# First layer of a hybrid network: channels on partitions, split fp32r projections with streamed weights

**Profile.** The page is one execution under the profiler, slowest core; times in us unless marked ns, Lnnn a source line. Parts: engine busy times, 40 slices in busy tenths (PEclk is TensorE's granted clock), DMA queues, the critical chain, the costliest instruction groups (busy, mean ns, idle before and its releaser), DMA issues. The chain is left out here.

```text
span 5598.8 us, 56628 instructions
## 1 busy us (share of the span) xinstructions
PE 4669.0 (83%) x17432; PEld 2893.3 (52%) x17432; DVE 2896.6 (52%) x4672; ACT 1518.0 (27%) x2377; POOL 1030.2 (18%) x927
## 2 busy tenths in 40 slices
PE   3889898999989998899986877777777159999998
PEld 1444454444544554445543544555544147777776
DVE  4555555555565555555553544444444645445553
ACT  0223222222223222222222211111111024444443
POOL 1122222222222222222221000000000112222221
PEclk8899888898889888899886888888887579999999
DMA  5000000000000000000001011101101135545553
GB/s 210 4 19 20 23 19 12 19 19 20 12 20 19 23 20 12 20 19 19 12 15 70 8 45 45 45 31 41 45 37 47 36 101 145 149 140 157 157 151 83
DMA packets 112506, 292.59 MB, mean 52 GB/s; under 512 B 13608, under 2 KB 15304, under 8 KB 111376
## 3 DMA queue, kind: packets, MB, share of 16 engines
q1 hardware_dynamic: 93424, 240.44, 12.5%
q0 software_dynamic: 18768, 48.26, 4.1%
HBM read 219.44 MB, written 69.21 MB: 52 GB/s over the span
## 5 line engine op out<-in xcount | busy, mean ns | idle before, releaser
L474 PE MATMUL psA<-xn,win 128*128 128x512 f32 x1152 | 565.8, 638 | 0.0
L729 DVE SCALAR_TENSOR_TENSOR cv<-raw,cw,cv 128x512 f32<-128x512 f32 x432 | 373.4, 864 | 308.4 <-ACT cv L619 298.2
L581 PE MATMUL psM<-wc,yT 128*128 128x512 f32 x1024 | 453.3, 596 | 23.0 <-ACT yT L665 23.0
L504 PE MATMUL psX<-win,xn 128*128 128x512 f32 x1024 | 458.2, 601 | 14.1 <-DVE st L834 12.8
L497 PE MATMUL psY<-xdt,ms 128*128 128x64 f32 x2048 | 360.0, 340 | 110.4 <-DVE ms L748 108.5
L497 PEld LDWEIGHTS psY<-xdt,ms 128*128 128x128 f32 x2048 | 337.5, 252 | 220.4 <-DVE ms L748 142.6
L630 ACT ACTIVATE es<-psArg 128x512 f32<-128x512 f32 x256 | 152.9, 597 | 851.4 <-PE psArg L488 654.6
L474 PEld LDWEIGHTS psA<-xn,win 128*128 128x128 f32 x1152 | 224.0, 204 | 243.1 <-issue 237.5
L748 DVE TENSOR_TENSOR ms<-es,gm 128x512 f32<-128x512 f32 x256 | 317.4, 1250 | 36.6 <-PE psY L497 32.0
L581 PEld LDWEIGHTS psM<-wc,yT 128*128 128x128 f32 x1024 | 192.4, 191 | 257.1 <-issue 229.5
L504 PEld LDWEIGHTS psX<-win,xn 128*128 128x128 f32 x1024 | 190.8, 191 | 245.5 <-issue 224.3
(11 more groups left out here) (294 smaller groups left out, 8193.3 us busy)
## 6 DMA issues: line engine op xcount, KB each, us to landing
wdr<-in_w_down SPq DMA_DIRECT2D x176, 512.0 KB, 3.9
wur<-in_w_up SPq DMA_DIRECT2D x32, 682.5 KB, 5.4
rows<-xrow SPq DMA_DIRECT2D x64, 272.0 KB, 2.1
xres<-in_x_tok SPq DMA_DIRECT2D x66, 256.0 KB, 2.7
gx<-in_x_ch SPq DMA_DIRECT2D x8, 2048.0 KB, 14.5
xc<-in_x_ch SPq DMA_DIRECT2D x16, 1024.0 KB, 5.3
tokens<-xres SPq DMA_DIRECT2D x64, 256.0 KB, 2.0
tb<-tokens SPq DMA_DIRECT2D x16, 1024.0 KB, 5.8
```

The lines of the kernel that those rows point to most:

```text
L474: mm = nc.tensor.matmul(bank[:, :], win[:, k, DIN + d * P:DIN + (d + 1) * P], xn[:, p, k, :], start=(k == 0), stop=(k == KC - 1))
L504: mm = nc.tensor.matmul(psX[:, j * 512:(j + 1) * 512], xn[:, p, k, c * P:(c + 1) * P], win[:, k, j * 512:(j + 1) * 512], start=(k == 0), s ...
L581: mm = nc.tensor.matmul(psM[:, :], yT[:, d, :], wc[:, d, :], start=(d == 0), stop=(d == DIN // P - 1))
L729: dveA.inc(nc.vector.scalar_tensor_tensor(cv[:, d % 2], raw[:, d, j:j + BLK], cw[:, d, j:j + 1], cv[:, d % 2], ALU.mult, ALU.add), f"c{x}{d}")
```

**Starting point.**

| | before |
|---|---|
| median of 3 runs | 5610.46 us (5595.26 to 5613.7) |
| the profiled execution, its own time | 5601.08 us |
| span of the profile | 5598.8 us |
| granted TensorE clock, mean | 0.872 |
| busy: PE / DVE / ACT / POOL | 83% / 52% / 27% / 18% |
| HBM read, written | 219.44 MB, 69.21 MB |

**Reference program.**

```python
t = x.reshape(Bb, C, Ltok).transpose(0, 2, 1)                 # tokens, C = 512
xn = (t - mu) * lax.rsqrt(var + EPS) * ln_w + ln_b
zxbcdt = jnp.einsum('blc,dc->bld', xn, in_proj_w)             # z 1024, xBC 1152, dt 16
xBC = silu(depthwise_conv4(xBC) + conv1d_b)
dt = softplus(dt + dt_bias); A = -exp(A_log)
def step(h, inp):                                             # 16 heads, 64 x 64 state each
    h = h * exp(dtt * A) + einsum('bh,bhp,bs->bhps', dtt, xt, Bt)
    y = einsum('bhps,bs->bhp', h, Ct)
y = (ys + D * xh) * silu(z)
y = y * rsqrt(mean(y * y) + EPS) * rms_w
out = relu(bn(conv2d_1x1(y @ out_proj_w.T)))
x = x + out                                                   # then layer 1: attention, experts
```

**Modification.** The first layer is rewritten.

- Projections: xn and the weights are split into a part rounded to fp32r (hi) and a rest (lo), and each product is hi·hi + hi·lo + lo·hi. The split weights (18 tiles of 512 KB: 8 of z, 1 of dt, 9 of xBC) are made in the setup, written to HBM, and read again for each block through a ring of 3 buffers. The output projection has the same three products, with weights that stay in SBUF.
- z and dt have channels on partitions as well; dt is transposed back.
- y is formed with channels on partitions: xdt is the stationary operand and the masked decay matrix the moving one, and the state's part, scaled beforehand by the decay of the token (ce), is summed in the same PSUM banks. The state is 128 x 8 x 128, block-diagonal by pairs of heads. y is no longer transposed.
- The decay argument of 4 heads is one matmul of 51 rows; three of the rows come through HBM.
- The sum of squares is a square on ScalarE, three additions on GpSimd and a small matmul.
- The gate is moved from GpSimd to VectorE; the order of all work is a new table, in which the output of a chunk is made during the next chunk.

The core of the diff:

```diff
-        win = sb("win", [P, KC, 2192])
-        wc = sb("wc", [P, DIN // P, C])
+        wch = sb("wch", [P, NZ, C], F32R)
+        wcl = sb("wcl", [P, NZ, C], F32R)
...
+                    sp.dma_start(wsplit[:, :, 0].rearrange("t p n -> p t n"), winh[:, :, :].bitcast(F32)).then_inc(ws_out, 16)
+                    sp.dma_start(wsplit[:, :, 1].rearrange("t p n -> p t n"), win[:, :, :]).then_inc(ws_out, 16)
...
+        FILL = {(0, "F1"): ["z0"], (0, "F2"): ["z1"], (0, "F3"): ["z2", "z3"], (0, "F4"): ["z4", "z5", "gn"], (0, "F5"): ["z6", "z7", "n0", "n1"],
+                (1, "F1"): ["n2", "n3"], (1, "F2"): ["b0"], (1, "F3"): ["b1", "b2"], (1, "F4"): ["b3", "dt"], (1, "F5"): ["x0", "dT"],
+                (2, "F1"): ["p1", "x1"], (2, "F2"): ["x2"], (2, "F3"): ["cs", "x3"], (2, "F4"): ["x4"], (2, "F5"): ["x5"],
+                (3, "F1"): ["x6"], (3, "F2"): ["t3"], (3, "F3"): ["x7"], (3, "F4"): ["x8"], (3, "F5"): ["xe", "r0", "r1"]}
+        ORDER = ["Oy", "e0", "x", "e1", "Ohi", "gb", "Olo", "a0", "F1", "Oss", "Oout", "a1", "yo", "d0", "F2", "Ores", "a2", "d1", "F3", "a3", "d2", "F4", "d3", "st", "F5"]
...
+                def load_w(k):
+                    sp.dma_start(wt[:, k % RW].rearrange("p a n -> p (a n)").bitcast(F32), wsplit[k].rearrange("p a n -> p (a n)")).then_inc(wt_in[k % RW], 16)
...
-                            mm = nc.tensor.matmul(bank[:, :], win[:, k, DIN + d * P:DIN + (d + 1) * P], xn[:, p, k, :], start=(k == 0), stop=(k == KC - 1))
+                def project(bank, k, turns):
+                    s = k % RW
+                    pe.wait_ge(wt_in[s], 16 * (turns + k // RW + 1))
+                    for i in range(KC):
+                        q = slice(i * P, (i + 1) * P)
+                        nc.tensor.matmul(bank[:, :], wt[:, s, 0, q], xnh[:, i, :], start=(i == 0), stop=False)
+                        nc.tensor.matmul(bank[:, :], wt[:, s, 0, q], xnl[:, i, :], start=False, stop=False)
+                        mm = nc.tensor.matmul(bank[:, :], wt[:, s, 1, q], xnh[:, i, :], start=False, stop=(i == KC - 1))
...
-                    nc.tensor.matmul(psArg[:, :], j, sel[:, g * 512:(g + 1) * 512], start=True, stop=False, skip_group_check=True)
-                    for h in range(4):
-                        mm = nc.tensor.matmul(psArg[:, h * P:(h + 1) * P], sel[:, (4 * g + h) * P:(4 * g + h + 1) * P], i, start=False, stop=True, skip_group_check=True)
+                        mm = nc.tensor.matmul(psArg[:, :], csN[0:51, p, tok], rhsA[0:51, c % 2, g * 512:(g + 1) * 512], start=True, stop=True)
...
-                        mm = nc.tensor.matmul(psY[:, hh * HD:(hh + 1) * HD], ms[:, g % 2, h * P:(h + 1) * P], xdt[:, hh * HD:(hh + 1) * HD], start=True, stop=True)
+                        q, u = hh // 2, hh % 2
+                        mm = nc.tensor.matmul(psY[u * HD:(u + 1) * HD, q * P:(q + 1) * P], xdt[:, hh * HD:(hh + 1) * HD], es[:, g % 2, h * P:(h + 1) * P],
+                                              start=False, stop=True, skip_group_check=True)
...
-                            mm = nc.tensor.matmul(psX[:, j * 512:(j + 1) * 512], Cc, st[:, j * 512:(j + 1) * 512], start=True, stop=True)
+                        for q in range(NZ):
+                            mm = nc.tensor.matmul(psY[:, q * P:(q + 1) * P], st[:, q, :], ce[:, q, :], start=(q % 4 == 0), stop=False, skip_group_check=True)
...
-                            mm = nc.tensor.transpose(psY[:, d * P:(d + 1) * P], yo[:, d * P:(d + 1) * P], ident[:, :])
...
-                            mm = nc.tensor.matmul(psM[:, :], yT[:, d, :], wc[:, d, :], start=(d == 0), stop=(d == DIN // P - 1))
+                            nc.tensor.matmul(bank[:, :], yh[:, d, :], wch[:, d, :], start=(d == 0), stop=False)
+                            nc.tensor.matmul(bank[:, :], yh[:, d, :], wcl[:, d, :], start=False, stop=False)
+                            mm = nc.tensor.matmul(bank[:, :], yl[:, d, :], wch[:, d, :], start=False, stop=(d == NZ - 1))
...
+                        dveB.inc(nc.vector.tensor_tensor(ce[:, :, :], ce[:, :, :], cm[:, p, tok].unsqueeze(1).to_broadcast([P, NZ, P]), ALU.mult), f"ce_{c}")
...
+                        for d in range(NZ):
+                            ins = nc.vector.scalar_tensor_tensor(yb[:, d, :], xs[:, p, d, tok], dcol[:, d:d + 1], psY[:, d * P:(d + 1) * P], ALU.mult, ALU.add)
+                        dveO.inc(nc.vector.tensor_tensor(yb[:, :, :], yb[:, :, :], zs[:, :, tok], ALU.mult), f"yg_{c}")
...
+                        dveO.inc(nc.vector.tensor_tensor(flat(yl), flat(yb), flat(yh).bitcast(F32), ALU.subtract), f"lo_{c}")
```

More of the change, by code:

```diff
@@ L174, in _ @@
                     pe.wait_ge(w_in, 16 * len(loads))
+                    pe.wait_ge(a_s, 5 + KC)
+                    nc.tensor.matmul(gps[0][:, :], ones[:, :], bn[:, 3, :], start=True, stop=True).then_inc(t_s, 1)
                     pe.wait_ge(a_s, 6 + KC)
-                    nc.tensor.matmul(gps[0][:, :], ones[:, :], bn[:, 3, :], start=True, stop=True).then_inc(t_s, 1)
-                    pe.wait_ge(a_s, 7 + KC)
-                    for dk in range(DIN // P):
+                    for dk in range(NZ):
                         for k in range(KC):
@@ new lines, in first_layer, with runs, prior @@
+        bank_of = {u: i % 2 for i, u in enumerate(banks)}
+        PRO, FIRST, STEADY, LAST, END = range(5)
+        def runs(u, mode):
+            if u[0] == "z":
+                return mode != PRO
+            if u[0] == "o":
+                return mode != PRO and not (mode == FIRST and u == f"o{CH-1}")
+            return mode != LAST
+        def prior(u, mode):
+            same = [x for x in banks if bank_of[x] == bank_of[u]]
+            i = same.index(u)
+            if mode != END:
+                for x in reversed(same[:i]):
+                    if runs(x, mode):
+                        return x, False
+            if mode == PRO:
+                return None, False
+            for x in reversed(same):
+                if runs(x, LAST if mode == END else STEADY if mode != FIRST else PRO):
+                    return x, True
@@ new lines, in first_layer @@
+        per_chunk = lambda *xs: [f"{x}_{c}" for c in range(CH) for x in xs]
+        peA = Count(sem("pe_a"), [u for u in A_ALL if u in bank_of])
+        peZ = Count(sem("pe_z"), [f"z{d}" for d in range(NZ)])
+        peB = Count(sem("pe_b"), per_chunk("e0", "x", "e1", "gb", "a0", "a1", "yo", "d0", "a2", "d1", "a3", "d2", "d3", "st"))
+        peO = Count(sem("pe_o"), per_chunk("ss", "out"))
+        conv = lambda d: [f"h{d}", f"ca{d}", f"cb{d}", f"cc{d}", f"g{d}"] + ([f"s{d-1}"] if d else [])
@@ new lines, in first_layer @@
+        dveO = Count(sem("dve_o"), per_chunk("y", "yg", "lo", "rv", "o1", "o2"))
+        actA = Count(sem("act_a"), sum(([f"xf{k}", f"hi{k}"] for k in range(KC)), []) + ["dts"]
+                     + sum(([f"raw{d}", f"cv{d}"] + ([f"th{d-1}"] if d else []) for d in range(ND)), []) + [f"th{ND-1}"])
+        actP = Count(sem("act_p"), "abs e et0 et1 wend".split())
+        actZ = Count(sem("act_z"), [f"th{d}" for d in range(NZ)])
+        actB = Count(sem("act_b"), per_chunk("E0", "E1", "n0", "x0", "n1", "x1", "n2", "x2", "n3", "x3"))
@@ L309, in first_layer, with prev @@
         t1_out = [sem(f"t1_out{i}") for i in range(2)]
-        after = {("s1", 0): [0], ("s2", 0): [1], ("s3", 0): [2], ("s4", 0): [3], ("s7", 0): [4, 5],
[3 rows of a table removed]
-        def walk(engine, stage_a, stage_p, stage_b, before=None):
+        TURN = {f"z{d}": d for d in range(NZ)} | {"dt": NZ} | {f"x{d}": NZ + 1 + d for d in range(ND)}
+        PER = NW // RW
+        def prev(count, engine, t, name, c):
+            if c:
+                count.wait(engine, t, f"{name}_{c-1}")
+            else:
+                count.wait(engine, t, f"{name}_{CH-1}", 1)
@@ L320, in walk @@
+        def walk(engine, stage_a, stage_z, stage_b, stage_o, before=None):
             if before:
                 before()
[L322 to L333, removed]
@@ L334, in walk, with slot @@
-            with engine.Fori(0, NB - 1) as b:
-                step(b * 2, 0, False)
-                step(b * 2 + 1, 1, False)
-            step(NBLK - 2, 0, False)
-            step(NBLK - 1, 1, True)
-        x_ch, x_tok, t1 = io["x_ch"], io["x_tok"], io["t1"]
+            for n in A_ALL:
+                stage_a(0, 0, n, PRO)
+            def slot(t, p, mode):
+                for c in range(CH):
+                    for s in ORDER:
+                        if s[0] == "F":
+                            for u in FILL[(c, s)]:
+                                if u[0] == "z":
+                                    stage_z(t, p, int(u[1:]), mode)
+                                elif mode != LAST:
+                                    stage_a(t + 1, 1 - p, u, mode)
+                        elif s[0] != "O":
+                            stage_b(t, p, s, c, mode)
+                        elif c:
+                            stage_o(t, p, s, c - 1, mode)
```

(207 more changed lines are left out.)

713 lines of the change are left out of this document (332 added, 381 removed), and 3 rows, old and new, of the table after.

**Effect.** Slower: a run takes 4.5% more time than it did.

The kernel became slower: 5860.61 us (median of 4 runs, 5853.41 to 5862.01) against 5608.34 us for the kernel before (median of 4 runs), a ratio of 1.0451 with a 95% interval of 1.0431 to 1.0471. I had forecast 5290 us.

A forecast was written before the change was run, and what follows sets the result against it. The prediction took the first layer as bound by TensorE (busy 546 of 600 us): 153 us per block, 21 saved, times 16 about 335 us, less about 15 for weight setup, giving 5290 us, range 5080 to 5490.

The forecast's parts named there:

- TensorE's work falls from about 158 to 130 us per block: First layer: fp32r triples save about 20 us per block, dropped y transposes 4, cheaper decay and diagonal products perhaps 5.
- VectorE takes 15 to 20 us more per block: First layer: gating, low halves of y and xn, halos and D's product raise VectorE from about 99 to 115-119 us.
- TensorE's waits grow from 16 to 20 or 25 us per block: First layer: VectorE, almost as loaded as TensorE and tightly interleaved, raises TensorE's waits to some 20 to 25 us per block.
- the 16 us were mostly for VectorE's masks: First layer before the change: TensorE waits 16 us of a block, mostly for VectorE's masks.
- The weight stream: Weights read during the first layer's blocks: named only in the slower case, with VectorE's chain, as leaving TensorE waiting.
- the setup: Start of the kernel: splitting and storing the weights costs about 15 us, taken off the saving.
- The other way the prediction named: First layer: VectorE's in-order chain and the weight stream leave TensorE waiting 50 us per block, about 5720 us; slower 0.13.

**Why the prediction was wrong.**

The main cause of the slowdown is that TensorE, which works through a fixed list, meets at the head of each chunk the end of a chain over three engines with too little work in front of it: its waits grew from 292 to 909 us over the first layer, 268 us of them for the sum of squares at that chain's end, while its work fell by 368 us. The order of the work, not TensorE's amount of it, decides: with the same instructions in another order (two units of the next block's work ahead of the output of the last chunk, and the norm's transposes together) the kernel took 5450 us: 410 us less than the change's 5861 us and 2.75% less than the kernel before.

**TensorE's work falls from about 158 to 130 us per block: nearly right.** Over the first layer TensorE was busy 2612 us before and 2244 us after, 368 us or 23 us per block less, where 28 were forecast. In the other order, with fewer waits, the same matmuls kept it busy for 2182 us, 27 us per block less than before. Which part of that belongs to the split into fp32r products and which to the transposes and loads that went wasn't tried by itself.

**VectorE takes 15 to 20 us more per block: too high.** It was busy 1594 us before and 1766 us after, 11 us per block more. So VectorE's load in total isn't what stopped TensorE, and in the faster order it was busy longer still, 1836 us.

**TensorE's waits grow from 16 to 20 or 25 us per block: this step failed.** They grew from 292 us over the layer, 18 per block, to 909 us, 57 per block: 39 us more where 4 to 9 were forecast, against 23 us of work saved. (That the 16 us were mostly for VectorE's masks was misread too: the masks were the largest wait, but 48 of 114 us in the stretch that was read.) I had drawn the waits from the engines' loads (VectorE almost as loaded as TensorE), and not from the chain that the new table has at the head of each chunk: D's product and the sum with it, the gate, xdt, ce and the low half of y on VectorE, the rounding and the square on ScalarE, then the weighted x (xdt times a weight, for the state) and three additions on GpSimd, 11.3 us in one chunk. TensorE's list has the sum of squares, and behind it all 24 output products of 512 columns, after one unit of filling work (a piece of the next block's projections and norm). It waited 268 us for the sum of squares, 163 us for the layer norm's transposes, whose VectorE steps stood behind that chain, and 171 us for the residual add, which frees a PSUM bank. Taking the output products ahead of the sum of squares, one swap in the table, saved 181 us; putting a second unit, the state's part and a diagonal product ahead of both saved 335 us, in which the wait for the sum of squares fell to 22 us and, besides, that for the residual add to 52 us; putting the norm's four transposes together in one gap saved another 75 us.

**The chain was lengthened by VectorE and GpSimd holding each other up.** The low half of y took 2.59 us; it started while GpSimd was at the weighted x, GpSimd's first addition then took 2.24 us, and the first mask behind it 1.74 us. At the very end of the layer, where no weighted x is made, the same instructions of the same kernel took 1.23 and 1.26 us:

```profile
3286.16 1.23 DVE L980 TENSOR_TENSOR yl<-yb,yh 128x1024 fp32r<-128x1024 f32 x1 [1.11 <-ACT yh L797]
```

```profile
3287.26 1.26 POOL L521 TENSOR_TENSOR sq<-sq 128x512 f32<-128x512 f32 x1 [11.51 <-ACT sq L798]
```

With GpSimd's additions cut to one column the mask took 0.68 us, the pass for y as long as before, and the kernel 5728 us, 133 us less in the unchanged order; so the length of the chain counts as well as the work ahead of its end. The Trainium skill's page "SBUF — State Buffer", section "Who interferes with whom", says that a VectorE instruction with two SBUF inputs contends with a GpSimd instruction that reads SBUF, over a shared port pair that is locked exclusively. The traces here agree (an addition of four elements took 1.18 us and ended with VectorE's pass).

**The clock: a consequence, left out of the sum.** The granted clock over the first layer fell from 0.88 to 0.81. The following windows of 4 us are of the kernel after, around the head of one chunk, in which the low half of y begins at 1032.1 us.

```profile
1024.00:1028.00 4.00, 2.95 (x24) 2.04 (x23) 3.58 (x11) 1.20 (x2) 1.56 (x4) 1.00 0.32 120
1028.00:1032.00 4.00, 0.00 (x0) 0.00 (x0) 3.97 (x7) 2.36 (x3) 1.10 (x1) 0.65 0.00 0
1032.00:1036.00 4.00, 0.00 (x0) 0.00 (x0) 4.00 (x4) 0.76 (x2) 3.92 (x3) 0.50 0.00 0
...
1040.00:1044.00 4.00, 2.66 (x6) 2.16 (x7) 2.00 (x5) 0.00 (x0) 1.33 (x3) 0.50 0.00 0
1044.00:1048.00 4.00, 4.00 (x14) 3.15 (x13) 0.00 (x0) 0.00 (x0) 0.00 (x0) 0.71 0.00 0
1048.00:1052.00 4.00, 4.00 (x31) 3.15 (x30) 0.69 (x1) 1.23 (x2) 0.23 (x1) 1.00 0.00 0
```

TensorE (the first busy column after the length) stood still for these 8 us (in all from 1027.3 to 1038.2 us), and the clock (third column from the end) went to 0.50, the lower of its two levels, 1.2 GHz of 2.4. It stayed there into the output products, whose records of 0.63 us start 0.43 us apart; at the full clock the split products start 0.23 us apart. So a wait at the head was paid for a second time in the products behind it. The page "TensorE: Matmul & The Clock Gate" of the Trainium skill, part 1, describes this fall after idle time and the return with work; the windows agree (0.50 after the wait, 1.00 again from 1048 us, with the output products running). That it is a consequence the other orders show: with two units of work ahead of the output TensorE waited 671 us, not 909, the clock was 0.84, the same matmuls took 94 us less, and the first of each three output products 421 ns on average, not 504. It doesn't follow the waits alone: in the fastest order they were 558 us, but the clock was 0.84 as well and the matmuls took 62 us less, not 94.

**The weight stream and the setup don't matter.** The sum gave the stream no cost, rightly: with loads of a sixteenth of the width the kernel took 5857 us, as long as the change. For the setup it had 15 us; the first transposes of the layer norm started at 127.0 us instead of 118.8, about 8 us later.

**The other way the prediction named came nearest**: VectorE's in-order chain and the weight stream leave TensorE waiting 50 us per block, 5720 us; a slower kernel was given a chance of 0.13. The wait was 57 us per block and the time 5861 us. The chain ended on GpSimd, though, not on VectorE, and the weight stream had no part in it.

What stays open: in the fastest order TensorE still waits 558 us, half of them for the masks, for the exponentials and for ScalarE's decay factors (100, 95 and 80 us), against 292 us before. Whether an order exists that reaches the forecast 5290 us wasn't tried, nor the residual add's place by itself.

**What to carry to other kernels.**

When the work of a tuned schedule is rebuilt, less work on the busiest engine is only worth what the order lets it keep: for each point where the in-order engine needs another's result, add up that result's chain from its start (here 11.3 us over three engines), and put beside it the work that stands ahead of that point. A busy share below 60% on VectorE (56% here) says nothing of this. If a wait tops the list after such a change, move its consumer behind other work first, before any instruction is made cheaper: here one swap of two entries gave 181 us, and three additions cut to almost nothing 133 us. Then read the whole list of waits again: with more work put in front, some of the waiting moved to the masks and the exponentials.

**What the runs showed of the hardware.**

- A VectorE pass with two operands in SBUF that takes 1.23 us by itself took 2.59 us when it met a GpSimd multiplication of two SBUF operands, and a GpSimd addition of four elements per partition took 1.18 us when it met that pass.
- After a wait of TensorE of 10.9 us the granted clock was 0.50, and the output products that followed started 0.43 us apart at first, not 0.23.
- Streaming 18 tiles of 512 KB per block, 65 GB/s in the stretch looked at, cost nothing that can be measured: 5857 us without most of it, 5861 us with it.
